# Attention scores: destination terms spread over the partitions by DMA, in place of score matmuls

### What does this kernel compute?

```python
# eight heads, k = 32
xh = (x @ W_proj) split into heads
scores = leaky_relu(a_src[:, :, :, None] + a_dst[:, :, None, :] + b_att, 0.2)
att = softmax(where(adj > 0, scores, -1e30))
x = layernorm(x + relu(att @ xh))
# three layers, mask = adj + eye > 0
for l in range(3):
    scores = leaky_relu(si[:, :, None] + sj[:, None, :] + attn_b[l], 0.2)
    attn = softmax(where(mask, scores, -inf))
    h = layernorm(x + attn @ x, g1[l], beta1[l])
    x = layernorm(h + gelu(h @ W1[l] + b1[l]) @ W2[l] + b2[l], g2[l], beta2[l])
# a last residual and layernorm
```

### What does the change do?

The score matmuls, the transposes of units' destination terms, their row buffers, the matmuls that made the heads' destination rows and the early slots' warming matmuls are gone. The heads' destination terms are eight more columns of the projection; SyncE stores them element by element into DRAM and loads each head's terms back into all partitions, into the buffer that later holds the head's weights (six buffers instead of four). A unit's terms make the same round trip. VectorE adds the edges to the terms in SBUF and takes the maximum in the same instruction, one for each graph. GpSimd adds the heads' bias to the source terms. SyncE's early weight loads move into the slots. The diff, cut to its core:

```diff
-    RX, RS, RE0, RE1, RW, RG = 8, 4, 2, 6, 4, 4
+    RX, RS, RE0, RE1, RW, RG = 8, 4, 2, 6, 6, 4
...
+        head_terms = nc.dram_tensor("head_terms", [GROUPS, G * H, P], F32).ap()
+        unit_terms = nc.dram_tensor("unit_terms", [GROUPS * L, NG], F32).ap()
...
+            def head_terms_out(k):
+                sp.wait_ge(s_src, (k + 1) * G)
+                sp.dma_start(head_terms[k].rearrange("x p -> p x"), ends0[:, k % 2, 1, :, :].rearrange("p g h -> p (g h)"),
+                             allow_slow_non_contiguous=True).then_inc(s_rows_out, 16)
+
+            def head_terms_in(k, h):
+                n = k * H + h
...
+                wait(sp, s_hb, n - RW + 1)
+                sp.wait_ge(s_rows_out, 16 * (k + 1))
+                sp.dma_start(w0[:, n % RW, :].rearrange("p (g n) -> p g n", g=G),
+                             head_terms[k].rearrange("(o g h) n -> h o g n", o=1, h=H)[h].broadcast_to([P, G, N]))\
+                  .then_inc(s_hd[n % RW], 16)
+
+            def unit_terms_through(k, l):
+                r = rank[k, l]
+                sp.wait_ge(s_sd, (r + 1) * G)
+                sp.dma_start(unit_terms[r].rearrange("(g p) -> p g", g=G), sd[:, r % 2, G:2 * G],
+                             allow_slow_non_contiguous=True)\
+                  .then_inc(s_sd_out, 16)
+                sp.wait_ge(s_sd_out, 16 * (r + 1))
+                wait(sp, s_pT, r)
+                sp.dma_start(w1[:, :], all_partitions(unit_terms[r], NG)).then_inc(s_sd_in, 16)
...
             for j in range(FIRST, LAST + 1):
+                k, xk = early_of(j, 1), early_of(j, 0)
+                if k is not None:
+                    for h in range(RW, H):
+                        head_terms_in(k, h)
+                if unit(j + 2):
+                    unit_terms_through(*unit(j + 2))
+                if xk is not None:
+                    head_terms_out(xk)
+                    for h in range(0, RW):
+                        head_terms_in(xk, h)
...
                 if unit(j - 2) and unit(j - 2)[1] == L - 1:
                     store(unit(j - 2)[0])
+                if heads_of(j, 0) is not None:
+                    head_terms_out(heads_of(j, 0))
+                for f in range(FT):
+                    if scored(j + 1, f):
+                        head_terms_in(*scored(j + 1, f))
...
-            def keep_warm(bank_, n):
-
-                for _ in range(n):
-                    pe.matmul(bank_[:, :], ident_r[:, :],
-                              spread(ident_r[:, :].rearrange("p (o n) -> p o n", o=1), [P, G, P]), start=True, stop=True)
-
...
                 for d in range(KD):
-                    mm = pe.matmul(project_bank(k)[:, 0:D + H], xT[:, d, c], wp[:, d, 0:D + H],
+                    mm = pe.matmul(project_bank(k)[:, 0:PW], xT[:, d, c], wp[:, d, :],
                                    start=d == 0, stop=d == KD - 1)
...
-            def dst_rows(k):
...
-            def head_scores(k, h):
...
-            def turn_dst(k, l):
...
-            def scores(k, l):
...
+            def masked_max(rows, edges, top):
+                return dve.tensor_tensor_reduce(out=rows, in0=rows, in1=edges, scale=1.0, scalar=LOWEST,
+                                                op0=ALU.add, op1=ALU.max, accum_out=top)
 
             def head_max(k, h):
+
                 n = k * H + h
-                dve.wait_ge(s_hz, n + 1)
-                dve.tensor_reduce(neg_max0[:, h, :], score_bank(k, h)[:, :].rearrange("p (g n) -> p g n", g=G), AX_X,
-                                  ALU.max, negate=True).then_inc(s_hmax, 1)
+                dve.wait_ge(s_hd[n % RW], 16 * (n // RW + 1))
+                dve.wait_ge(s_edge0, k + 1)
+                for g in range(G):
+                    ins = masked_max(w0[:, n % RW, g * P:(g + 1) * P], edge0[:, k % RE0, g, :], max0[:, h, g:g + 1])
+                ins.then_inc(s_hmax, 1)
...
             def max_and_shift(k, l):
                 r = rank[k, l]
-                dve.wait_ge(s_z, r + 1)
-                dve.tensor_reduce(neg_max1[:, :], T[:, :].rearrange("p (g n) -> p g n", g=G), AX_X, ALU.max,
-                                  negate=True).then_inc(s_max, 1)
+                dve.wait_ge(s_sd_in, 16 * (r + 1))
+                dve.wait_ge(s_edge1, k + 1)
+                for g in range(G):
+                    ins = masked_max(w1[:, g * P:(g + 1) * P], edge1[:, k % RE1, g, :], max1[:, g:g + 1])
+                ins.then_inc(s_max, 1)
```

More of the change, by code:

```diff
@@ L18 @@
 MASKED = -(2.0 ** 100)
+LOWEST = -(2.0 ** 127)
 NO_EDGE = 2.0 ** 90
@@ L123, in graph_network @@
         bias1_part = sb("bias1_part", [P, NB])
-        batt = sb("batt", [H, 1])
+        batt = sb("batt", [P, H])
         attb = sb("attb", [P, L])
@@ L138, in graph_network @@
         adj_in = sb("adj_in", [P, G, N], I32)
-        edge0 = sb("edge0", [P, RE0, G, N], F32R)
+        edge0 = sb("edge0", [P, RE0, G, N], BF16)
         edge1 = sb("edge1", [P, RE1, G, N], BF16)
@@ L146, in graph_network @@
         xh = sb("xh", [P, 2, G, H, HC])
+        ends0 = sb("ends0", [P, 2, 2, G, H])
         srcs = sb("srcs", [P, 2, G, H])
-        rows0 = sb("rows0", [KR, NG], F32R)
         w0 = sb("w0", [P, RW, NG])
         hT = sb("hT", [P, NG])
-        neg_max0 = sb("neg_max0", [P, H, G])
+        max0 = sb("max0", [P, H, G])
         neg0 = sb("neg0", [P, H, G])
@@ L161, in graph_network @@
         sd_waste = sb("sd_waste", [P, 4, D], BF16)
-        rows1 = sb("rows1", [KR, P], F32R)
         w1 = sb("w1", [P, NG])
         pT = sb("pT", [P, NG])
-        neg_max1 = sb("neg_max1", [P, G])
+        max1 = sb("max1", [P, G])
         neg1 = sb("neg1", [P, G])
@@ L234, in graph_network @@
         s_ho_free = sem("heads_out_bank_read")
-        s_hz = sem("head_scores_ready")
+        s_rows_out = sem("head_terms_stored")
+        s_hd = [sem(f"head_terms_spread{i}") for i in range(RW)]
+        s_sd_out = sem("unit_terms_stored")
+        s_sd_in = sem("unit_terms_spread")
+        s_bias0 = sem("head_sources_ready")
         s_hmax = sem("head_max")
@@ L332, in store @@
                   .then_inc(s_out, 16)
+            def head_terms_out(k):
[4 more added lines that the diff above has]
+                n = k * H + h
+                if k == 0:
+                    sp.wait_ge(s_wp_ready, 1)
+                wait(sp, s_hb, n - RW + 1)
[12 more added lines that the diff above has]
+                sp.dma_start(w1[:, :], all_partitions(unit_terms[r], NG)).then_inc(s_sd_in, 16)
             load_x(0)
@@ L340, in _ @@
             load_x(2)
-            load_w2(0)
             load_x(3)
[L343 to L348, removed]
-            for j in range(FIRST, LAST + 1):
+            for j in range(FIRST, LAST + 1):
+                k, xk = early_of(j, 1), early_of(j, 0)
[8 more added lines that the diff above has]
+                        head_terms_in(xk, h)
+                if xk is not None and 2 <= xk + 1 < TEAM:
+                    load_adj(xk + 1)
+                for b in weight_blocks(j + 1):
+                    if b >= RS:
+                        load_w1(b)
+                if 0 <= j - FIRST - 1 < L:
+                    load_w2(j - FIRST - 1)
                 if heads_of(j + 1, 0) is not None:
@@ L362, in _ @@
                 .then_inc(s_rows, 16)
-            pool.dma_start(batt[:, :], b_att.rearrange("(h o) -> h o", o=1)).then_inc(s_batt, 16)
+            pool.dma_start(batt[:, :], all_partitions(b_att, H)).then_inc(s_batt, 16)
             pool.memset(ident[:, :], 0.0).then_inc(s_made, 1)
@@ L369, in _ @@
             pool.memset(off_diag[:, :], 1.0).then_inc(s_made, 1)
-            pool.memset(f32(sel[:, :]), 0.0).then_inc(s_made, 1)
-            pool.memset(f32(rows0[:, :]), 0.0).then_inc(s_made, 1)
-            pool.memset(f32(rows1[:, :]), 0.0).then_inc(s_made, 1)
             pool.memset(xh[:, :, :, :, KH:HC], 1.0).then_inc(s_made, 1)
-            pool.wait_ge(s_made, 8)
+            pool.wait_ge(s_made, 5)
             pool.affine_select(out=off_diag[:, :], in_=off_diag[:, :], compare_op=ALU.not_equal, fill=0.0,
@@ L378, in edges @@
             def edges(k):
-                wait(pool, s_hz, (k - RE0 + 1) * H)
+                wait(pool, s_hmax, (k - RE0 + 1) * H)
                 wait(pool, s_edge1, k - RE0 + 1)
@@ L386, in self_edges @@
             def self_edges(k):
-                pool.wait_ge(s_made, 9)
+                pool.wait_ge(s_made, 6)
                 pool.wait_ge(s_edge0, k + 1)
                 if k >= RE1:
-                    pool.wait_ge(s_z, rank[k - RE1, L - 1] + 1)
-                pool.tensor_tensor(edge1[:, k % RE1, :, :], f32(edge0[:, k % RE0, :, :]),
+                    pool.wait_ge(s_max, rank[k - RE1, L - 1] + 1)
+                pool.tensor_tensor(edge1[:, k % RE1, :, :], edge0[:, k % RE0, :, :],
                                    spread(off_diag[:, :].rearrange("p (o n) -> p o n", o=1), [P, G, N]),
@@ L407, in add_heads, with head_sources @@
```

(112 more changed lines are left out.)

34 lines of the change are left out of this document (removed).

### What did one profiled run look like?

The page is one execution under the profiler, slowest core; times in us unless marked ns, Lnnn a source line. Parts: engine busy times, 40 slices in busy tenths (PEclk is TensorE's granted clock), DMA queues, the critical chain, the costliest instruction groups (busy, mean ns, idle before and its releaser), DMA issues.

```text
span 1958.1 us, 27273 instructions
## 1 busy us (share of the span) xinstructions
PE 1828.1 (93%) x8971; PEld 1515.7 (77%) x9019; DVE 1243.2 (63%) x3745; ACT 1031.9 (53%) x2542; POOL 835.2 (43%) x1003
## 2 busy tenths in 40 slices
PE   6877699999999999999999999999999999999995
PEld 4655577887878787887888788787888788888884
DVE  4444545575657767565756778565755878667666
ACT  2544445565565566556556556556655644434431
POOL 4211213363354444344344445335436444445554
PEclk8666699999999999999999999999999999999998
DMA  5100000000000001000000001000000000000001
GB/s 212 60 17 7 11 1 1 17 1 7 1 1 17 12 12 49 17 1 6 1 1 1 28 12 49 17 1 7 1 1 1 12 12 22 1 1 1 1 1 43
DMA packets 31019, 32.30 MB, mean 16 GB/s; under 512 B 1288, under 2 KB 29216, under 8 KB 30880
## 3 DMA queue, kind: packets, MB, share of 16 engines
q1 hardware_dynamic: 29328, 27.27, 4.2%
q10 hardware_dynamic: 1424, 3.28, 0.4%
q0 software_dynamic: 128, 0.02, 0.0%
HBM read 22.17 MB, written 8.39 MB: 16 GB/s over the span
## 4 chain that ended last, share of the span: by engine, by line
PE 69%; ACT 19%; issue 6%; DVE 5%; POOL 0%; DMA 0%; ACTq 0%; POOLq 0%; DVEq 0%
PE bank L855 24%; ACT w L548 7%; PE bank L694 7%; PE bank L783 7%; PE bank L696 6%; PE bank L695 6%; PE bank L819 4%; PE bank L771 2%; ACT w L574 2%; ACT L574 2%; PE bank L828 2%; PE bank L740 2%; ACT w L538 2%; ACT L591 2%; PE bank L747 2%
## 5 line engine op out<-in xcount | busy, mean ns | idle before, releaser
L855 PE MATMUL bank<-w,gelu 128*128 128x256 f32 x3072 | 729.7, 380 | 1.2 <-DVE xs L1169 1.0
L855 PEld LDWEIGHTS bank<-w,gelu 128*128 128x128 f32 x3072 | 570.3, 190 | 88.0 <-issue 9.4
L591 ACT ACTIVATE gelu<-bank,bias 128x512 f32<-128x512 f32 x384 | 267.2, 696 | 538.1 <-PE bank L696 537.6
L694 PE MATMUL bank<-nT_hi,w_hi 128*128 128x512 f32 x768 | 361.6, 471 | 18.6 <-ACT gelu L591 17.1
L696 PE MATMUL bank<-nT_hi,w_lo 128*128 128x512 f32 x768 | 303.2, 395 | 0.0
L695 PE MATMUL bank<-nT_lo,w_hi 128*128 128x512 f32 x768 | 302.9, 394 | 0.0
L397 POOL TENSOR_TENSOR rstd_n<-vareps_n,half_neg 128x4 f32<-128x4 f32 x96 | 97.5, 1016 | 341.1 <-DVE vareps_n L1099 341.1
L405 POOL TENSOR_TENSOR xin<-xin,heads_out 128x256 f32<-128x256 f32 (+1 forms) x52 | 46.6, 896 | 455.3 <-DVE heads_out L1086 455.3
L548 ACT ACTIVATE w<-w,top,edged 128x128 f32<-128x128 f32 x512 | 205.1, 493 | 0.0
L421 POOL TENSOR_TENSOR xs<-xs,gamma 128x256 f32<-128x256 f32 x192 | 150.1, 782 | 103.2 <-PE bank L828 102.3
L783 PEld LDWEIGHTS bank<-xh,hT 128*128 128x128 f32 x1024 | 145.6, 211 | 58.2 <-ACT hT L554 34.7
(11 more groups left out here) (117 smaller groups left out, 2598.8 us busy)
## 6 DMA issues: line engine op xcount, KB each, us to landing
xin<-in_x_dram SPq DMA_DIRECT2D x16, 512.0 KB, 4.3
out_dram<-xs SPq DMA_DIRECT2D x16, 512.0 KB, 2.8
adj_in<-in_adj_dram SPq DMA_DIRECT2D x16, 256.0 KB, 3.1
xs<-in_L_gnn_W_dram SPq DMA_DIRECT2D x6, 512.0 KB, 10.5
w<-in_L_gnn_W_dram SPq DMA_DIRECT2D x3, 1024.0 KB, 8.3
attw<-in_L_gnn_attn_w_dram ACTq DMA_DIRECT2D x1, 768.0 KB, 9.4
gamma<-in_L_gnn_g_dram ACTq DMA_DIRECT2D x2, 384.0 KB, 12.5
shift<-in_L_gnn_beta_dram ACTq DMA_DIRECT2D x2, 384.0 KB, 13.3
```

The lines of the kernel that those rows point to most:

```text
L591: act.activation(gelu[:, e % RG, :], up_bank[f % 2][:, :], ACT.Gelu, bias=bias1[:, l * FT + f:l * FT + f + 1]).then_inc(s_g, 1)
L694: pe.matmul(dst, a_hi, b_hi, start=first, stop=False)
L855: mm = pe.matmul(half(down_bank[g], g), gelu[:, e % RG, c], w2[:, l, f, :], start=f == 0 and g % 2 == 0, stop=f == FT - 1 and g % 2 == 1)
```

### How long did it take before?

| | before |
|---|---|
| median of 3 (lowest to highest) | 1959.04 us (1956.82 to 1959.08) |
| profiled execution, time and span | 1959.86 us, 1958.1 us |
| busy TensorE, VectorE, ScalarE, GpSimd | 1828.1, 1243.2, 1031.9, 835.2 us |
| TensorE busy and granted clock, 420 to 1000 us | 561.93 of 580 us, 1.00 of full |
| TensorE busy and granted clock, 130 to 200 us (early slots) | 52.16 of 70 us, 0.63 of full |
| DMA | 32.30 MB, 31019 packets, mean 16 GB/s |
| chain of waits by engine | PE 69%, ACT 19%, issue 6%, DVE 5% |

### Did it help?

Change in run time: +11.3%.

The changed kernel takes 2177.82 us (2172.89 to 2184.32, four runs) against 1958.07 us (1956.82 to 1959.08, four runs): 1.1125 times as long, interval 1.1094 to 1.1156. It is slower by 220 us, where 1898 us had been forecast.

The account below looks back on a forecast made before the run. TensorE was taken to bound the steady part: 1959 us, less 106 for removed matmuls, plus 45 for late unit round trips, gave about 1898 us. Range 1850 to 1985, with chances 0.63 faster, 0.05 within 0.2%, 0.32 slower.

Parts of the forecast that it names:

- 45 us given back: Later slots: the unit's round trip comes late by perhaps 4 us, 12 times, adding 45 us to the time.
- zero in the early part: Early slots lose score pairs and warming matmuls but wait for a store and a load; counted as zero.
- The matmuls that leave: TensorE: later heads 44 us, units' score matmuls 29, groups' destination rows 22, units' edge matmuls 11; together about 106 us leave.
- TensorE bounds the steady part: Between 420 and 1000 us TensorE is busy 561.93 of 580 us, so removed matmuls shorten slots of about 34 us.
- the store's price: Heads' store of 4,096 single elements: 256 per engine at 45 ns each make about 12 us.
- The round trip: A heads' spread landing near 942 us would just do; the unit's trip queues behind it, perhaps 4 us late.
- The strongest way to the other side: Elements cost 90 ns or more, store 25 us, maxima over 12 us late in 12 slots, early stalls; near 2010 us.
- VectorE's longer maxima: VectorE: four masked maxima estimated at 1.3 us replace a 0.69 us reduction; about 2 us more per slot, fitting its gaps.

### Why was the prediction wrong?

The measured outcome has one main cause: each group's destination terms leave for DRAM as 4,096 single elements of 4 bytes, and that store takes 16.6 to 18.4 us on the path, 16 times. With that store alone turned into 128 rows of 128 bytes (which brings the terms in an order the scores cannot use) the kernel took 1910.49 us in place of 2177.82, and SyncE's wait for it fell from 275.1 to 18.0 us. In the forecast's sum two terms stand for this: 45 us given back in the later slots, where 194 were measured, and zero in the early part, where 86.6 were.

- **The matmuls that leave were read rightly.** The forecast took about 106 us off, from the chain's 0.23 us pieces of the heads' score pairs, 0.61 us of a unit's and 1.83 us of a group's rows. By these a period of three slots should lose 8.0 us. With both stores made of rows (1877.16 us) it lost 6.9 (111.3 to 104.4), and from the first unit's feed-forward sum to the last unit's 86 us of the 106 showed. The slots without heads lost 0.7 of the 0.84 us forecast, in the changed kernel itself. That TensorE bounds the steady part was right as well: 556.52 of 580 us busy with both stores short.
- **The step that failed is the store's price.** The forecast took a queue's mean time per packet, 45 ns over mostly larger packets, multiplied by 256 elements for each of 16 engines, and had 12 us. Measured are 16.6 to 18.4 us. It is more than a size: the packets alone kept about to the forecast, being over 9.2 us after the issue in the store at 449.97 us and 7.5 to 12.4 us after it in all 16. Then 7.85 us passed in that store with the DMA engines 0.03 busy until the semaphore came, and the forecast had nothing for them. So recorded packet time does not give a store's length. What does is the time from issue to the semaphore, and the kernel before had no store of this form to read it from.
- **The round trip was placed one step too short.** The forecast let the unit's trip queue 4 us behind the heads'. SyncE runs store, wait, loads, store, wait, load in order, and the unit's store of 512 elements is itself 8.6 to 13.4 us long, a price that the forecast did not work out. Of that too most lies behind the last packet (7.66 of 8.9 us). The unit's maximum came 33.5 us into the slot and not 16.4; the slot behind the first later projection grew from 35.8 to 53.3 us. Eleven such slots lost 17.6 us each on average, 194 us, where 45 us had been set down for twelve (the twelfth store lies in the early part). Sending the unit's terms ahead of the heads' loads gave 70 us back. Rows for the unit's store, once the heads' had them, gave another 33; with the unit's elements 64 bytes apart and the heads' store as long as before, the kernel took 2088.42 us, 89 less.
- **The early slots were counted as zero, and cost 86.6 us.** The forecast named the wait for a store and a load there and set it at zero without working it out. Five heads' stores (17.68, 17.31, 16.61, 17.45 and 16.80 us) lie bare on the chain, as each group's heads start only when its projection has gone through DRAM. With the heads' terms stored as rows the first unit's feed-forward sum started at 304.0 us, against 381.0 in the changed kernel and 294.4 before; with both stores as rows at 297.9. So zero is near the mark (3.5 us over it) only where both stores are short.
- **The strongest way to the other side was named, with too small a time.** It had elements twice as dear, the maxima over 12 us late in 12 slots and the early slots stalled too, at about 2010 us. The maxima were 7 and 17 us late, but the loss in the eleven slots and the early part together was 280 us, against 56 gained. The range ended at 1985 us and did not even include that case.
- **VectorE's longer maxima did not matter.** Four masked maxima take 0.92 us undisturbed, where 1.3 had been estimated and the old reduction took 0.69. All of them are still in the kernel with both stores as rows, which is faster than the kernel before.

What a store of single elements is can be read from the packets: the heads' rows took exactly 16 x 3,968 packets away, one for each element less one for each row. The Trainium skill says this in "DMA: Bandwidth & Descriptors", under "Rules for kernel authors": a last dimension that is strided becomes one descriptor for each element, and should be made contiguous. This trace agrees, with one packet for each element. What it costs is measured here: 17.02 us against 1.41.

### What carries over to other kernels?

A transfer made of single elements is priced by a measured transfer of that form, from issue to semaphore, and not by a mean packet time: here the semaphore came 5 to 10 us after the last packet. When work moves from an engine to a round trip through DRAM, add up the whole series on the issuing queue (store, wait, load, and what stands behind it in order) and compare the sum with the slack at the reader; here 35 us of trips, begun 2 us ahead of a slot, met a reader that wanted the terms 16 us into it. If the terms can be laid out so that each partition stores one run, even a run of 16 bytes, the store shrinks several times (17.02 to 1.41 us with runs of 128 bytes; SyncE's waits for the unit's store from 458.3 to 111.3 us in all with runs of 16). But the order of terms that the loads need must then be made somewhere else. That was not tried, so no run here shows a kernel that computes the right scores and is faster than the one before.

### What did the runs show of the hardware?

- A store of 4,096 elements of 4 bytes took 16.6 to 18.4 us; the same bytes as 128 rows of 128 bytes took 1.41 us.
- In the store at 449.97 us the packets were over after 9.2 us, with the DMA engines 0.61 busy; the semaphore came 7.85 us later, with the engines 0.03 busy. For a store of 512 elements (505.27 us) the two parts were 1.27 and 7.66 us. What the time behind the packets is was not shown.
- A store of 512 elements took 8.9 us when the elements of 128 partitions lay side by side in DRAM, and 2.8 us when each partition had its own 256 bytes, with 64 bytes between elements. The 4,096 elements, 8 bytes apart in such blocks, showed no such difference (17.02 and 17.33 us). Whether a wider spacing would shorten them was not tried.
- Two stores of single elements in flight together: the one of 512 took 21.70 us beside the one of 4,096, and 12.14 us behind it. For the last 12 us of the 21.70 the DMA engines were 0.00 busy.
- A store takes longer behind loads: the unit's store as rows took 1.4 us alone (404.64 to 406.06) and 5.3 us behind three loads of 256 KB (370.76 to 376.04).
- A wait costs more than its length. The granted clock was 1.00 while the heads' store ran and TensorE had work, and 0.65 in a stretch of 4.7 us in which TensorE was idle, that is partly at 1.2 GHz and not at 2.4; after 13.07 us of idle time its next matmuls took 0.63 us in place of 0.39. Over the whole kernel the same 8,353 matmuls are recorded as 1739.2 us of busy time in the changed kernel (mean granted clock 0.897) and as 1689.0 us with both stores as rows (0.953).
